# A graph layer's row score reaches the partitions through a DRAM row instead of TensorE transposes

**Trace summary.** The page is one execution under the profiler, slowest core; times in us unless marked ns, Lnnn a source line. Parts: engine busy times, 40 slices in busy tenths (PEclk is TensorE's granted clock), DMA queues, the critical chain, the costliest instruction groups (busy, mean ns, idle before and its releaser), DMA issues.

```text
span 1517.7 us, 27376 instructions
## 1 busy us (share of the span) xinstructions
PE 1506.1 (99%) x10268; PEld 1393.2 (92%) x10268; DVE 1000.8 (66%) x2318; ACT 789.9 (52%) x1649; POOL 421.1 (28%) x892
## 2 busy tenths in 40 slices
PE   7999999999999999999999999999999999999999
PEld 6889999899998999989998899988999899998999
DVE  5855767567675676746767476774766648676484
ACT  4634746356463564545645365453745537455381
POOL 6232142322323223222322223132241322503221
PEclk9999999999999999999999999999999999999999
DMA  4210312103111031110221112220112201221021
GB/s 140 84 56 1 112 43 70 56 3 110 57 56 57 15 98 57 56 57 20 94 70 48 51 42 72 70 77 22 55 58 70 98 1 58 68 72 57 1 74 38
DMA packets 54978, 88.79 MB, mean 59 GB/s; under 512 B 3392, under 2 KB 21440, under 8 KB 54848
## 3 DMA queue, kind: packets, MB, share of 16 engines
q1 hardware_dynamic: 54160, 86.52, 17.4%
q10 hardware_dynamic: 688, 0.53, 0.1%
HBM read 78.65 MB, written 8.39 MB: 57 GB/s over the span
## 4 chain that ended last, share of the span: by engine, by line
PE 98%; DVE 1%; DMA 0%; ACT 0%; issue 0%; ACTq 0%; DVEq 0%
PE ps L895 32%; PE ps L897 31%; PE ps L896 31%; PE ps L913 3%; PE ps L1098 0%; DMA wq_raw<-wq_dram 0%; DVE p_work L761 0%; PE ps L869 0%; DVE a_lo L773 0%; DVE p_lo L765 0%; PE ps L883 0%; DVE t_lo L797 0%; PE ps L891 0%; ACTq L471 0%; DVE r_lo L661 0%
## 5 line engine op out<-in xcount | busy, mean ns | idle before, releaser
L895 PE MATMUL ps<-r_hi,a_hi 128*128 128x258 f32 (+1 forms) x1536 | 437.4, 285 | 0.0
L897 PE MATMUL ps<-r_hi,a_lo 128*128 128x258 f32 (+1 forms) x1536 | 432.2, 281 | 0.0
L896 PE MATMUL ps<-r_lo,a_hi 128*128 128x256 f32 x1536 | 432.2, 281 | 0.0
L372 POOL TENSOR_SCALAR ve<-mv 128x1 f32<-128x1 f32 x248 | 56.1, 226 | 985.1 <-DVE mv L648 976.1
L896 PEld LDWEIGHTS ps<-r_lo,a_hi 128*128 128x128 f32 x1536 | 290.4, 189 | 1.9
L895 PEld LDWEIGHTS ps<-r_hi,a_hi 128*128 128x128 f32 x1536 | 289.3, 188 | 2.2
L897 PEld LDWEIGHTS ps<-r_hi,a_lo 128*128 128x128 f32 x1536 | 290.2, 189 | 0.0
L483 ACT ACTIVATE h<-x,nmr,rstd 128x256 f32<-128x256 f32 x192 | 116.9, 609 | 214.9 <-POOL nmr L376 214.9
L652 DVE TENSOR_TENSOR ht_lo<-ps,ht_hi 128x256 fp32r<-128x256 f32 x192 | 77.1, 418 | 142.6 <-ACT ht_hi L488 141.0
L374 POOL TENSOR_TENSOR rstd<-ve,minus_half 128x1 f32<-128x1 f32 x248 | 146.2, 590 | 20.7
L895 PE MATMUL ps<-r_hi,p_hi 128*128 128x258 f32 x512 | 144.7, 283 | 0.8 <-DVE p_lo L765 0.8
(11 more groups left out here) (131 smaller groups left out, 3582.3 us busy)
## 6 DMA issues: line engine op xcount, KB each, us to landing
adj_in<-adjT_dram SPq DMA_DIRECT2D x128, 512.0 KB, 3.7
out_dram<-x SPq DMA_DIRECT2D x15, 512.0 KB, 2.9
x_in<-x_dram SPq DMA_DIRECT2D x7, 1024.0 KB, 5.6
x_in<-x_dram SPq DMA_DIRECT2D x4, 256.0 KB, 5.2
w_raw<-w_dram SPq DMA_DIRECT2D x1, 512.0 KB, 7.7
wk_raw<-wk_dram SPq DMA_DIRECT2D x1, 512.0 KB, 8.3
bk_raw<-bk_dram SPq DMA_DIRECT2D x1, 384.0 KB, 8.8
wk_raw<-wk_dram ACTq DMA_DIRECT2D x1, 256.0 KB, 4.0
```

Source lines behind the costliest of these rows:

```text
L372: gp.tensor_scalar(ve[:, j:j + 1], mv[:, j, 1:2], LN_EPS, 1.0, ALU.add, ALU.mult).then_inc(ve_done, 1)
L895: mm(out, a_hi_, b_hi, start=first, stop=False)
L896: mm(out[:, 0:b_lo.shape[-1]], a_hi_, b_lo, start=False, stop=False)
L897: return mm(out, a_lo_, b_hi, start=False, stop=last)
```

**Old kernel.**

| what | value |
|---|---|
| time, median of 3 (lowest to highest) | 1519.91 us (1519.82 to 1520.33) |
| the profiled execution: its time, its span | 1519.55 us, 1517.7 us |
| TensorE (PE) busy | 1506.1 us, 99% of the span |
| VectorE (DVE), ScalarE (ACT), GpSimd (POOL) busy | 1000.8, 789.9, 421.1 us |
| chain that ended last, share of TensorE | 98% |
| the transposes of si (L1098) | 64, median 272 ns each |
| copies of the half rows to `si8` (L557) | 16, median 599 ns each |
| DMA, mean over the span | 59 GB/s |

**Computes.**

```python
Xw = X @ Wv + bv
sj = Xw @ aw[:d, 0]
si = Xw @ aw[d:, 0]
e = jax.nn.leaky_relu(sj[:, None, :] + si[:, :, None] + ab[0], negative_slope=0.2)
alpha_matrix = A * jnp.exp(e)
transition = alpha_matrix / (jnp.sum(alpha_matrix, axis=-1, keepdims=True) + 1e-12)
for k in range(3):
    H = H + Xk @ Wk[k] + bk[k]
    Xk = jnp.einsum('bij,bjd->bid', transition, Xk)
return jax.nn.relu(H)
```

**Modification.** Step R of the last layer has one more ScalarE instruction, which writes 0.8 si of its block into a column of `si_col`. When four blocks are done, SyncE writes the four columns as half a row to DRAM, waits for the write, and reads the half row back, broadcast over the 128 partitions, into `si8`. Both trips are placed between adjacency loads 9 and 10 of a graph. Steps I and C are gone. The exponentials wait for the loads. The sequences of all engines are made anew; those of the last layer are shown.

```diff
-WEIGHTS_PE = ("O4 O5 T0 T1 O6 T2 J0 J1 T3 I0 O7 J2 T4 J3 T5 G0 I1 I2 I3 J4 T6 J5 G1 T7 J6 G2 I4 I5 J7 G3 I6 I7 G4 "
-              "G5 V0 G6 G7 V1 V2 V3 V4 V5 V6 V7")
-WEIGHTS_ACT = ("N0 N1 H0 H1 N2 N3 R0 R1 H2 H3 N4 N5 R2 H4 H5 R3 N6 C0 R4 H6 N7 E0 H7 R5 R6 G0 G1 R7 W0 C1 E1 E2 G2 "
-               "G3 W1 E3 W2 G4 W3 G5 G6 E4 E5 W4 W5 G7 E6 E7 W6 W7 K0 K1 K2 K3")
+WEIGHTS_PE = ("O4 O5 T0 T1 O6 J0 J1 T2 T3 O7 J2 T4 T5 J3 G0 J4 J5 T6 T7 G1 J6 J7 G2 G3 G4 G5 G6 G7 V0 V1 V2 V3 V4 "
+              "V5 V6 V7")
+WEIGHTS_ACT = ("N0 N1 H0 H1 N2 N3 R0 R1 H2 N4 H3 N5 H4 R2 R3 H5 N6 N7 R4 H6 H7 R5 G0 R6 G1 R7 E0 G2 E1 W0 G3 W1 E2 "
+               "E3 G4 G5 W2 W3 E4 E5 W4 G6 W5 G7 E6 E7 W6 W7 K0 K1 K2 K3")
...
-                for s in range(8, 16):
+                for s in range(8, 10):
+                    freed(i, s)
+                    load_adj(i, s)
+                for c in range(2):
+                    si_row(i, c)
+                for s in range(10, 16):
                     freed(i, s)
                     load_adj(i, s)
...
+            def si_row(i, c):
+
+                sp.wait_ge(sicol_done, i * NB + BPC * (c + 1))
+                sp.dma_start(si_d[0, chunk(c)].rearrange("(j p) -> p j", p=P),
+                             si_col[:, BPC * c:BPC * (c + 1)],
+                             allow_slow_non_contiguous=True).then_inc(si_written, 16)
+                sp.wait_ge(si_written, 16 * (2 * i + c + 1))
+                sp.dma_start(si8[:, chunk(c)], si_d[:, chunk(c)].partition_broadcast(P)).then_inc(si_loaded, 16)
...
-                        act.wait_ge(si_done, i * NB + j - R3_RING + 1)
+                    sc.mul(si_col[:, j:j + 1], ps[:, pj_bank(l, j), D + 1:D + 2], 0.8).then_inc(sicol_done, 1)
                     sc.copy(r3[:, j % R3_RING], ps[:, pj_bank(l, j), 0:D + 2]).then_inc(r3_done, 1)
...
-            def si_copy(i, c):
-                act.wait_ge(si_done, i * NB + (c + 1) * BPC)
-                sc.mul(si8[:, chunk(c)], ps[:, SI_BANKS[c]], 0.8).then_inc(si_read, 1)
...
                 if v == 0:
                     act.wait_ge(res_done, i * RES + L2 + BPC)
-                    act.wait_ge(si_read, i * 2 + 1)
+                    act.wait_ge(si_loaded, 16 * (2 * i + 1))
                 elif v == NV // 2:
                     act.wait_ge(res_done, i * RES + L2 + NB)
-                    act.wait_ge(si_read, i * 2 + 2)
+                    act.wait_ge(si_loaded, 16 * (2 * i + 2))
...
-            def si_row(i, j):
-
-                c = j // BPC
-                pe.wait_ge(r3_done, i * NB + j + 1)
-                if j % BPC == 0:
-                    pe.wait_ge(res_read, i * RES + SI_FREE[c])
-                nc.tensor.transpose(ps[:, SI_BANKS[c], blk(j % BPC)],
-                                    r3[:, j % R3_RING, D + 1:D + 2].broadcast_to([P, P]),
-                                    ident[:]).then_inc(si_done, 1)
```

More of the change, by code:

```diff
@@ L55 @@
             L3B: (0, 1, 2, 3, 4, 6, 0, 1)}
[L63 to L68, removed]
@@ L70 @@
-BLOCKS_PE = ("b0 b1 b2 a3 c4 d4 d5 c5 c6 d6 c7 d7 b3 f4 P0 P1 f5 f6 P2 P3 e4 e5 T0 e6 e7 f7 T1 J0 T2 P4 P5 J1 J2 "
-             "T3 P6 P7 J3 T4 F0 F1 T5 J4 F2 F3 T6 T7 J5 F4 J6 J7 F5 F6 F7")
-BLOCKS_ACT = ("N4 N5 B4 N6 B5 B6 N7 B7 A0 A1 n0 n1 H0 A2 A3 n2 H1 H2 n3 R0 H3 R1 n4 R2 n5 H4 H5 n6 R3 n7 R4 H6 H7 "
-              "R5 R6 R7")
-BLOCKS_DVE = ("x4 s4 x5 s5 x6 x7 s6 B4 s7 B5 B6 B7 A0 A1 X0 X1 S0 X2 S1 S2 X3 S3 H0 A2 A3 H1 H2 X4 R0 X5 S4 S5 H3 "
-              "R1 X6 R2 S6 X7 S7 H4 H5 R3 H6 R4 R5 H7 R6 R7")
@@ L80 @@
-WEIGHTS_PE = ("O4 O5 T0 T1 O6 T2 J0 J1 T3 I0 O7 J2 T4 J3 T5 G0 I1 I2 I3 J4 T6 J5 G1 T7 J6 G2 I4 I5 J7 G3 I6 I7 G4 "
-              "G5 V0 G6 G7 V1 V2 V3 V4 V5 V6 V7")
-WEIGHTS_ACT = ("N0 N1 H0 H1 N2 N3 R0 R1 H2 H3 N4 N5 R2 H4 H5 R3 N6 C0 R4 H6 N7 E0 H7 R5 R6 G0 G1 R7 W0 C1 E1 E2 G2 "
-               "G3 W1 E3 W2 G4 W3 G5 G6 E4 E5 W4 W5 G7 E6 E7 W6 W7 K0 K1 K2 K3")
-WEIGHTS_DVE = ("X0 S0 X1 S1 X2 X3 S2 S3 H0 H1 X4 X5 S4 S5 X6 H2 H3 R0 S6 X7 H4 H5 S7 R1 R2 R3 R4 H6 H7 P0 R5 R6 R7 "
-               "W0 P1 P2 W1 P3 W2 W3 P4 P5 W4 W5 D0 Y0 P6 P7 W6 Y1 Y2 Y3 W7")
@@ L86 @@
[L86 to L90, removed]
+FIRST_LAYER_PE = ("J0 S0 J1 S1 S2 J2 J3 S3 J4 J5 W0 S4 J6 J7 W1 S5 W2 W3 W4 S6 S7 S8 S9 W5 W6 W7 S10 S11 S12 W8 W9 S13 "
+                  "W10 S14 W11 S15 W12 a0 a1 a2 W13 W14 W15")
@@ new lines @@
+FIRST_LAYER_ACT = ("R0 R1 E0 A0 P0 E1 R2 R3 R4 E2 R5 P1 A1 E3 P2 P3 R6 R7 E4 P4 E5 A2 A3 E6 P5 E7 P6 P7 A4 E8 E9 P8 P9 "
+                   "A5 E10 N0 B0 E11 P10 P11 N1 E12 P12 E13 N2 N3 B1 B2 A6 E14 A7 P13 P14 E15 B3 P15")
+FIRST_LAYER_DVE = ("R0 M0 R1 L0 R2 M1 R3 A0 R4 M2 R5 L1 L2 M3 A1 L3 R6 M4 L4 M5 A2 A3 R7 M6 M7 L5 L6 L7 A4 M8 M9 x0 x1 "
+                   "x2 L8 s0 s1 s2 L9 x3 M10 M11 L10 L11 A5 M12 B0 s3 M13 L12 B1 B2 A6 M14 L13 L14 M15 B3 A7 L15")
+BLOCKS_PE = ("a3 b0 b1 b2 c4 c5 d4 c6 d5 c7 d6 d7 b3 e4 P0 P1 P2 e5 P3 e6 e7 f4 f5 T0 f6 f7 J0 T1 T2 P4 P5 P6 J1 "
+             "T3 P7 J2 T4 J3 T5 F0 F1 F2 F3 T6 J4 J5 T7 J6 F4 J7 F5 F6 F7")
@@ new lines @@
+BLOCKS_ACT = ("N4 B4 N5 B5 N6 B6 N7 B7 A0 A1 n0 n1 H0 n2 A2 A3 n3 H1 H2 R0 H3 R1 n4 n5 R2 R3 n6 H4 H5 H6 n7 R4 H7 "
+              "R5 R6 R7")
+BLOCKS_DVE = ("x4 s4 x5 x6 s5 x7 s6 s7 B4 B5 B6 B7 A0 A1 X0 S0 X1 X2 S1 S2 X3 S3 H0 A2 A3 H1 X4 R0 H2 X5 X6 S4 S5 "
+              "R1 H3 R2 X7 S6 S7 R3 H4 H5 H6 R4 H7 R5 R6 R7")
+WEIGHTS_PE = ("O4 O5 T0 T1 O6 J0 J1 T2 T3 O7 J2 T4 T5 J3 G0 J4 J5 T6 T7 G1 J6 J7 G2 G3 G4 G5 G6 G7 V0 V1 V2 V3 V4 "
+              "V5 V6 V7")
+WEIGHTS_ACT = ("N0 N1 H0 H1 N2 N3 R0 R1 H2 N4 H3 N5 H4 R2 R3 H5 N6 N7 R4 H6 H7 R5 G0 R6 G1 R7 E0 G2 E1 W0 G3 W1 E2 "
+               "E3 G4 G5 W2 W3 E4 E5 W4 G6 W5 G7 E6 E7 W6 W7 K0 K1 K2 K3")
@@ new lines @@
+WEIGHTS_DVE = ("X0 S0 X1 S1 X2 X3 S2 S3 H0 H1 X4 X5 S4 S5 X6 H2 S6 H3 X7 R0 S7 H4 H5 R1 R2 R3 H6 H7 R4 R5 R6 R7 P0 "
+               "P1 W0 W1 P2 P3 W2 W3 P4 P5 W4 W5 D0 P6 P7 Y0 W6 W7 Y1 Y2 Y3")
+WEIGHTS_POOL = "N0 N1 N2 N3 N4 N5 N6 N7 S0 S1 S2 K4 K5 K6 S3 S4 K7 S5 S6 S7 B0 B1"
+FIRST_PE = "M0 M1 b0 b1 T0 T1 c0 o0 c1 T2 +J0 T3 +J1 T4 t0 T5 t1 +J2 +J3 T6 T7 +S0 +S1 t2 t3 +S2"
+FIRST_ACT = "N0 N1 H0 N2 N3 H1 N4 H2 H3 N5 +R0 H4 N6 +R1 H5 t0 N7 t1 H6 H7 +R2 +E0 +E1 +A0 +R3 t2 t3"
+FIRST_DVE = ("S0 S1 S2 S3 S4 S5 S6 S7 M0 M1 C0 B0 G0 H0 V0 H1 H2 H3 +R0 +R1 H4 H5 t0 t1 H6 H7 +M0 +M1 +R2 +R3 t2 "
@@ L91 @@
              "t3")
-FIRST_POOL = "N0 N1 W0 N2 N3 W1 W2 W3 W4 b0 b1 b2 b3 b4 b5 b6 b7 K0"
+FIRST_POOL = "N0 W0 N1 N2 N3 W1 W2 W3 W4 K0 b0 b1 b2 b3 b4 b5 b6 b7"
 EARLY_PE, EARLY_ACT, EARLY_DVE = ({step[1:] for step in order.split() if step[0] == "+"}
                                   for order in (FIRST_PE, FIRST_ACT, FIRST_DVE))
-LAST_PE = "E0 E1 E2 T0 T1 E3 F4 F5 T2 T3 F6 F7 T4 T5 O4 T6 T7 O5 t0 t1 O6 O7 t2 t3"
-LAST_ACT = "K4 N0 N1 N2 K5 K6 N3 K7 H0 H1 H2 H3 N4 N5 H4 H5 N6 N7 H6 H7 t0 t1 t2 t3"
@@ L99 @@
-LAST_DVE = ("S0 K0 K1 K2 K3 D4 S1 D6 S2 Y4 Y5 S3 Y6 Y7 S4 H0 H1 S5 H2 S6 S7 H3 H4 H5 H6 H7 X0 X1 X2 X3 t0 t1 X4 "
+LAST_PE = "E0 E1 E2 T0 E3 T1 F4 T2 F5 T3 F6 F7 T4 T5 O4 T6 T7 O5 t0 t1 O6 O7 t2 t3"
+LAST_ACT = "K4 K5 K6 N0 N1 N2 K7 H0 N3 H1 H2 N4 H3 N5 N6 H4 H5 N7 H6 H7 t0 t1 t2 t3"
+LAST_DVE = ("K0 K1 S0 K2 K3 D4 S1 S2 D6 Y4 Y5 Y6 Y7 S3 H0 S4 S5 S6 S7 H1 H2 H3 H4 H5 H6 H7 X0 X1 X2 X3 X4 t0 t1 "
             "X5 X6 X7 t2 t3")
@@ L188, in gnn_program @@
         sj = sb("sj", [P, NB])
+        si_col = sb("si_col", [P, NB])
+        si_d = nc.dram_tensor("si_row", (1, N), F32).ap()
         esj = sb("esj", [P, NB])
@@ L219, in gnn_program @@
         den_done, rden_done, x2_done, out_done = sem("den_done"), sem("rden_done"), sem("x2_done"), sem("out_done")
-        si_done, si_read = sem("si_done"), sem("si_read")
+        sicol_done, si_written, si_loaded = sem("sicol_done"), sem("si_written"), sem("si_loaded")
         at_done, athi_done, atlo_done = sem("at_done"), sem("athi_done"), sem("atlo_done")
@@ L261, in gnn_program @@
         COLUMN_BANKS = (6, 7)
-        SI_BANKS = (3, 0)
-        SI_FREE = (L2 + 4, L2 + 6)
         GH_BANKS = (1, 2, 7, 6, 5, 4, 7, 6)
@@ L588, in _ @@
                      "N": lambda i, j: norm(i, 1, j), "B": lambda i, j: h_split(i, 1, j)}
-            steps = {"N": norm, "n": norm, "H": ht, "R": right, "B": h_split, "A": at_split, "C": lambda i, l, c: si_copy(i, c),
+            steps = {"N": norm, "n": norm, "H": ht, "R": right, "B": h_split, "A": at_split,
                      "E": lambda i, l, v: exp3(i, v),
@@ L1054, in run @@
                         group(i, f, j)
-                    elif what == "I":
-                        si_row(i, j)
                     elif what == "G":
@@ L1122, in weighed @@
                     pe.wait_ge(g1_done, i * NB + 2)
-                    pe.wait_ge(si_read, i * 2 + 2)
+                    pe.wait_ge(res_read, i * RES + L2 + 6)
                 elif v == NV // 2:
```

**Estimate beforehand.** The prediction took TensorE to bound the kernel everywhere: 64 transposes fewer save 6.7 us, with the DRAM trips and the later adjacency load hidden, giving 1513.3 us, range 1511.0 to 1519.0.

**Effect.**

| what | before | after |
|---|---|---|
| time, median of 4 | 1519.87 us (1519.66 to 1520.33) | 1620.03 us (1617.83 to 1621.3) |
| the profiled execution: time, span | 1519.55, 1517.7 us | 1619.21, 1617.4 us |
| granted clock of TensorE, mean | 1.0 | 0.976 |

The account below looks back on a forecast made before the run.

Parts of the forecast that it names:

- TensorE bounds the kernel, and 64 transposes fewer are time saved: On TensorE, which hardly waits: 8 transposes fewer per graph, 64 at about 0.105 us each, save 6.7 us.
- Write and read together take 6 to 8 us: Each half row's trip through DRAM, write, landing and 256 KB read, was estimated at 6 to 8 us.
- Both halves fit in their gaps: Between a half's last copy and its first use: 7.8 us for the first, 11.4 us for the second, enough for each trip.
- The next adjacency load would be a microsecond late and hidden: On SyncE's queue: the load behind the second trip goes out about a microsecond late, which should be hidden.
- The strongest other side: Slow four-byte pieces: a half takes about 13 us, ScalarE's exponentials start 2 us late per graph, about 1529 us; slower given 0.13.

**Why the prediction missed.**

The kernel was forecast at 1513.3 us, faster, and took 1620.03, slower by 6.6%.

- **TensorE bounds the kernel, and 64 transposes fewer are time saved.** The mechanism held. With the write and its wait left out, and the half rows read from another array, the kernel took 1514.32 us against 1519.97 of the kernel before on the same chip. The size was a little off: 0.105 us for one, read from the starts of the matmuls around a pair, times 64 gave 6.7 us; TensorE's busy time fell by 5.2 us, 0.081 for one.
- **Write and read together take 6 to 8 us.** This step failed. They took 8.5 and 4.4 us, 12.9 together, in a graph looked at closely; the writes took 9.5 us in the mean of 16. The estimate came from a load of 128 pieces of 8 bytes that landed in 2.5 us. That row was of another kind: a read from DRAM, where the change writes to it, and writes 4-byte neighbours. The trace of the changed kernel counts 512 packets between 345.7 and 346.7 us and none from there to 353.2, while the landing comes at 353.27. So the bytes had moved, and the time is in the confirmation. With the same 2 KB cut in 128 pieces of 16 bytes, and nothing else changed but the order of the row, the write landed in 1.4 us and the kernel took 1514.1 to 1514.8 us. With 128 pieces of 4 bytes it still took 8.1 us. With 512 pieces of 4 bytes placed 64 or 512 bytes apart it took about 2 us, and the kernel, its half rows read from another array, 1513.99 us.
- **The main cause.** Pieces of 4 bytes written side by side in DRAM are confirmed only some 7 us after they have moved, and everything waits for it: the read of the half row, ScalarE's exponentials, and the queue. The cut of the write alone makes the difference between 1514.7 and 1620 us. That it is the neighbourhood, and not the size or the number of the pieces, two kernels show that read their half rows from another array: with 512 pieces side by side, and nobody waiting for the write before the read, 1568.37 us; with the 512 set apart and waited for, 1513.99. What in the memory path makes neighbours slow no run here shows. The Trainium skill, "Perfetto Trace Analysis", section "DMA Instruction — HWDGE (DVE, Sync)", says that a transfer's last descriptor updates the semaphore only after its write is complete, and that "This can cause a surprisingly long delay especially when the write target is HBM". By that rule the landing is later than the last packet; the trace agrees, 7.2 us after it here, but the same target gave 1.4 us for the 16-byte pieces, so HBM as a target is not enough. The Trainium skill, "DMA: Bandwidth & Descriptors", section "Specifications", says that for transfers under 512 bytes the DMA engine reads, modifies and writes. That rule alone does not tell the three cuts apart: all are under 512 bytes, and the 16-byte pieces and the 4-byte pieces set apart are not slow.
- **Both halves fit in their gaps.** This step hung on the failed one. In the graph looked at, TensorE stood still for 3.64 us behind a trip of 12.9 us, so by an estimate from these two a trip of up to 9.3 us would have fitted, the forecast 6 to 8 us too. The step had two holes of its own. It took the first half's gap, 7.8 us, from the old sequences; in the new ones block 7's column came 6.4 us after block 3's (344.58 to 350.99). And it put each half's trip beside its own gap, while both go through one queue with a wait in it: the second half was ready at 351.2 us, its write went out at 353.65 behind the first trip and took 10.3 us.
- **The next adjacency load would be a microsecond late and hidden.** It was about 4 us late (364.32 against 360.05) and not hidden: VectorE waited 6.72 us for it, and TensorE lost 35.9 us in 8 waits over the run. When the second half's trip was issued by GpSimd, this wait was gone, and the kernel took 1587.46 us.
- **The strongest other side was named, at 1529 us.** It had the cause, slow four-byte pieces, and the length of a trip, about 13 us, but priced the stall at 2 us per graph. The stalls were 8.7 us per graph (69.4 / 8), because of the second wait, and the lower clock granted after a stall (0.51 between 358 and 365 us) stretched the matmuls by another 35.5 us in all, 4.4 per graph. Less 5.2 us for the transposes, that is the 99.7 us by which the span grew.

**What to carry to other kernels.**

The price of the transfer was its landing, not its bytes or packets. Read such a price only from a row of the same direction, piece size and layout in DRAM; where no row has them, measure before moving work from an engine to it. Here a layout with 16 bytes side by side per partition kept the gain (1514.73 us), but its row comes out in another order of the nodes, and no run shows what it costs to use or to undo that order. Pieces spaced out made the write fast too, but no run reads such a row back. A queue with waits in it is a chain: ask what stands behind them. And an idle of 3.64 us on the engine that set the time cost its own length and some 5 us at the lower clock behind it.

**What the hardware showed unexpectedly.**

- A write of 512 pieces of 4 bytes, side by side in DRAM, landed after 9.5 us in the mean (median 10.0); 128 such pieces after a median of 8.1; the same 512 pieces 64 or 512 bytes apart after 1.9; 128 pieces of 16 bytes, side by side, after 1.4.
- A read in the same queue that needs nothing of such a write landed after 10.4 us with the write ahead of it, and after 3.1 without it, although its 256 KB had moved within 3 us of its issue. With such a write open that GpSimd had issued, SyncE's read of the first half landed after 7.2 us instead of 5.0.
- TensorE was granted half its clock after an idle of 3.64 us, and all of it again from 365.0 us on; 35.5 of the 104.9 us between the changed kernel and the one without the write are matmuls that took longer, at a mean granted clock of 0.976 against 1.0.
